# A DLRM tower on eight cores: the result turned into one row, and filler matmuls ahead of layer 1

## The chip, the cores and the metric

The kernel runs on the eight cores of one Trainium2 chip. Each core takes 64 of the 512 samples and runs the same program on its own share; nothing passes between cores. The metric is the device time of the slowest core, in microseconds (us), and a kernel's time is the median over its runs.

## What is computed

The reference gathers one row of 16 numbers from each of 39 tables for each sample, passes them through three layers of a compressed interaction network, sums each direct feature over the 16 numbers, and ends in a small multilayer perceptron:

```python
e = stack([tbl_f[ids[:, f]] for f in range(39)], axis=1)     # [512, 39, 16]
x0 = xk = e
for W, b in ((w0, b0), (w1, b1), (w2, b2)):
    z = relu(einsum('bhd,bkd,hks->bsd', x0, xk, W) + b)      # s = 128
    # layers 0 and 1: the first 64 rows are the next xk, the other 64 are direct
    # layer 2: all 128 rows are direct
logit = sum(concat(direct), axis=-1)                         # [512, 256]
h = relu(concat([logit, dense_ctx]) @ W_top1 + b_top1)       # [512, 512]
h = relu(h @ W_top2 + b_top2)                                # [512, 256]
y = h @ W_top3                                               # [512, 1]
```

## The kernel before, in words

A core's 64 samples are two chunks `c` of 32, so each matmul has 512 moving columns (16 numbers by 32 samples). The work is written out by hand on each engine, with semaphores between them, and no scheduler touches it.

- GpSimd (POOL) gathers the table rows with 20 indirect DMAs (line 269), ten for a chunk. VectorE (DVE) turns them into `xt[c]` (lines 408 to 413), with the field on the partition.
- TensorE (PE) spreads `xt[c]` by one-hot weights (`spread`, lines 494 and 503) into rotated layouts in PSUM, and ScalarE (ACT) copies these to `x0[c]` in pairs (line 302, semaphore `laid[c]`). `spread_item(c, 0)` writes the part for layer 0 and items 1 to 5 write two layouts each.
- A layer is a number of groups. DVE multiplies two layouts by the layer's input (line 438 or 443), and PE multiplies the products by weights and adds them up in the bank `z(s)` of the step `s` = (layer, chunk). A whole group (line 511) is a plain fp32 product of two matmuls, and the trace has two records for each fp32 matmul. A split group (lines 521, 522, 525) takes a high and a low part as fp32r, made by ACT (line 310) and by DVE or POOL (lines 449, 276).
- When a step's groups are done, ACT applies bias and ReLU from `z(s)` into the banks `xk(c)` (line 313, `kept` and `swapped`), from which the next layer's products are made.

`TURNS_OF` is the order of all 48 groups, one digit for the step of each. It begins `0000 2222 1 1 1 1`: the four groups of layer 0 for chunk 0, then four of layer 1 for chunk 0, then those of layer 0 for chunk 1. So PE has nothing of its own between the last group of step 0 and the first of step 2, for which ACT has to write `xk(0)` and DVE has to make the product. Behind the first of these groups (position 4) PE spreads items 0 to 2 of chunk 1, which need `xt[1]` from DVE, the six ReLU writes of `xk(0)` and a free bank 7; behind the next one come items 3 and 4, which need the bank pairs that ACT copies items 1 and 2 out of.

At two places PE issues matmuls whose results nobody reads. `keep_busy` (line 555) runs `WARM_UP` = 3 times at the program's start. `keep_warm` stands ahead of the first group of step 2 and runs `FILL` = 0 times, so it is there in the code but issues nothing:

```python
def keep_warm():
    nc.tensor.matmul(banks[:, 2, :], columns[:, 0:PART], xt[0][:, :], start=True, stop=True)
```

It is one fp32r matmul of 128 by 512 into bank 2, with the operands of `spread_item`. Bank 2 is the sum of step 2 (`Z_BANK`), which its first group starts afresh.

The end of the program: `last_direct` (ACT, line 338) and `last_sum` (DVE, line 456) finish the logits, PE multiplies them by W_top1 (lines 602, 606), ACT and DVE apply the ReLU in turns (lines 376, 483), and PE multiplies by W_top2 into `h2_sum`, 64 samples by 256 (lines 603, 609). One DVE instruction (line 485) takes ReLU, multiplies by W_top3 and sums each row, so that the 64 results stand in one column, one number on each of 64 partitions. SyncE (SP) waits for `y_ready`, writes them out with one DMA (line 256) and waits for its landing (line 257).

Of the kernel before, what the change touches and what calls it, by code (L numbers as in the profile page):

```python
# [8 lines left out]
CORES = 8  # L9
FULL_BATCH, FIELDS, DIM = 512, 39, 16  # L10
BATCH = FULL_BATCH // CORES
# [34 lines left out]
WHOLE_SLOTS, RAW_SLOTS, PART_SLOTS = 4, 5, 5  # L46

LAG = 2
WARM_UP, FILL = 3, 0
TOP_AFTER = 1  # L50

STEPS = [(layer, c) for layer in range(3) for c in range(CHUNKS)]
# [54 lines left out]
def tower(nc, A, out):  # L107
    fp32, fp32r, i32 = mybir.dt.float32, mybir.dt.float32r, mybir.dt.int32
    ALU, ACT, AXIS = mybir.AluOpType, mybir.ActivationFunctionType, mybir.AxisListType
    RELU = ACT.Relu  # L110

    with ExitStack() as ctx:  # L112
        def sb(name, shape, dt=fp32):
            return ctx.enter_context(nc.sbuf_tensor(name, shape, dt))

        def sem(name):
            return ctx.enter_context(nc.semaphore(name))
# [10 lines left out]
        ident = sb("ident", [PART, PART])  # L128
# [28 lines left out]
        bt2 = sb("bt2", [1, H2])  # L157
        wt3 = sb("wt3", [BATCH, H2])
        terms = sb("terms", [BATCH, H2])
        y = sb("y", [BATCH, 1])  # L160

        banks = ctx.enter_context(nc.psum_tensor("banks", [PART, 8, N], fp32))

# [5 lines left out]

        h1_sum = [banks[:, n, 0:BATCH] for n in (7, 0, 3, 4)]  # L170
        h2_sum = banks[0:BATCH, 1, 0:H2]

        ids_in = sem("ids_in")
        w0_in = sem("w0_in")
# [32 lines left out]
        h1_dve = sem("h1_dve")  # L207
        h2_done = sem("h2_done")
        ones_ready = sem("ones_ready")
        y_ready = sem("y_ready")  # L210
        written = sem("written")

# [24 lines left out]
        @block.sync  # L237
        def _(sp):
            sp.dma_start(ids[:, :, :], A["ids"]).then_inc(ids_in, 16)
            sp.dma_start(w_whole[0:ROWS0, 0:T0, :], A["w0"]).then_inc(w0_in, 16)  # L240
            sp.dma_start(w0_rev[:, :, :], A["w0_rev"]).then_inc(w0_in, 16)

            for layer in (1, 2):
                sp.dma_start(w_split[:, SPLIT_ENDS[layer - 1]:SPLIT_ENDS[layer], :], A[f"split{layer}"]).then_inc(split_in[layer], 16)
            for layer in (1, 2):
                if WHOLE_ENDS[layer] > WHOLE_ENDS[layer - 1]:
                    sp.dma_start(w_whole[:, WHOLE_ENDS[layer - 1]:WHOLE_ENDS[layer], :], A[f"whole{layer}"]).then_inc(whole_in[layer], 16)
            sp.wait_ge(gathered[0], 16 * GATHERS)
            sp.dma_start(wt1[:, :, :], A["wt1"]).then_inc(top_in, 16)
            sp.dma_start(wt1_dense[:, :], A["wt1_dense"]).then_inc(top_in, 16)  # L250
            sp.dma_start(wt2[:, :, :], A["wt2"]).then_inc(top_in, 16)
            sp.dma_start(dense[:, :], A["dense"]).then_inc(top_in, 16)
            sp.dma_start(bt2[:, :], A["bt2"]).then_inc(top_in, 16)
            sp.dma_start(wt3[:, :], A["wt3"].to_broadcast([BATCH, H2])).then_inc(top_in, 16)
            sp.wait_ge(y_ready, 1)
            sp.dma_start(out, y[:, :]).then_inc(written, 16)
            sp.wait_ge(written, 16)

        @block.gpsimd
# [119 lines left out]
        def _(dve):  # L379
# [102 lines left out]
                dve.wait_ge(h1_done, m + 1)  # L482
                nc.vector.tensor_scalar(h1[:, m, :], h1_sum[m], small[:, BT1 + m:BT1 + m + 1], 0.0, ALU.add, ALU.max).then_inc(h1_dve, 1)
            dve.wait_ge(h2_done, 1)
            nc.vector.scalar_tensor_tensor(out=terms[:, :], in0=h2_sum, scalar=0.0, in1=wt3[:, :], op0=ALU.max, op1=ALU.mult, accum_out=y[:, :]).then_inc(y_ready, 1)

        @block.tensor
        def _(pe):
# [120 lines left out]
                ins = nc.tensor.matmul(h2_sum, h1[:, t, :], wt2[:, t, :], start=False, stop=(t == H1 // PART - 1))  # L609
            ins.then_inc(h2_done, 1)  # L610


def build(given):
    nc = bass.Bass("TRN2", target_bir_lowering=False)
    aps = {name[len("in_"):]: nc.dram_tensor(name, list(shape), mybir.dt.from_np(dtype), kind="ExternalInput").ap() for name, (shape, dtype) in given.items()}
    out = nc.dram_tensor("out_y", [BATCH, 1], mybir.dt.float32, kind="ExternalOutput").ap()
    tower(nc, aps, out)
    return nc

# [65 lines left out]
```

## Time and profile before

| | us |
|---|---|
| runs of the kernel before | 127.4 median of 3 (126.43 to 128.66) |
| the profiled execution, device time | 128.15 |
| its span on the slowest core (core 1), first to last instruction | 126.3 |
| what lies around the span | 1.85 |
| spans of the eight cores | 123.1 to 126.3 |
| PE busy on core 1 | 95.0 (75%) |
| DVE, ACT, POOL busy on core 1 | 83.0, 60.7, 59.6 |

All stretches are in us from the start of a core's span. Records of engines carry the line of the kernel; an entry with a trailing q (SPq, DVEq) is the engine's queue of waits and DMA issues. PE's granted clock is given as a share of full speed: 1.00 is 2.4 GHz and 0.50 is 1.2 GHz.

### The profile page before, as it was taken

To read this page: it belongs to the slowest core of one execution; us is meant where nothing else is said; L and a number is where in the kernel's file an instruction comes from. 1 tells how busy PE (TensorE), PEld (TensorE's weight loads), DVE (VectorE), ACT (ScalarE), POOL (GpSimd) and SP (SyncE) were. 2 spreads that over 40 slices of the span, in tenths; PEclk is the share of its full clock that TensorE was granted. 3 is DMA by queue.
4 is the path that set the end of the run, shared out by engine and by line. 5 is a ranking of instruction groups with operands and counts; after the bars stand their busy time and mean duration, and the time that the engine had idled before them with its cause. 6 is when DMAs were issued, how large, how long until landed. Compare 5 with 4: busy or idle time off the path is not lost.

```text
span 126.3 us, 1220 instructions; the slowest of 8 cores (123.1 to 126.3 us)
## 1 busy us (share of the span) xinstructions
PE 95.0 (75%) x298; PEld 55.7 (44%) x298; DVE 83.0 (66%) x84; ACT 60.7 (48%) x73; POOL 59.6 (47%) x40
## 2 busy tenths in 40 slices
PE   0000039699909999999999999999999997998400
PEld 0000023264304554646746565486766685675100
DVE  0631350438149859994989999987999999933100
ACT  0007600077185736395779916669845783321000
POOL 2487798778000000069149250998467399400000
PEclk9999999999995999999999999999999999998555
DMA  2899800750000000000000000000000000000000
GB/s 29 220 316 299 253 13 5 180 200 8 3 0 3 0 0 0 0 3 5 0 0 0 0 0 0 0 0 5 3 0 0 0 0 3 0 0 0 0 0 0
DMA packets 2294, 4.88 MB, mean 39 GB/s; under 512 B 879, under 2 KB 1264, under 8 KB 2160
## 3 DMA queue, kind: packets, MB, share of 16 engines
q1 hardware_dynamic: 1504, 4.65, 12.0%
q0 software_dynamic: 640, 0.17, 2.2%
q8 instruction: 2, 0.03, 0.1%
q14 instruction: 4, 0.03, 0.1%
q10 hardware_dynamic: 144, 0.00, 0.1%
HBM read 4.82 MB, written 0.00 MB: 38 GB/s over the span
## 4 chain that ended last, share of the span: by engine, by line
PE 51%; POOL 11%; issue 9%; DVE 9%; ACT 5%; DMA 4%; POOLq 3%; DVEq 0%; ACTq 0%
PE banks L511 29%; POOL emb L269 9%; PE banks L525 5%; PE banks L503 5%; PE banks L521 4%; PE banks L522 4%; POOLq L112 3%; DVE raw L443 3%; PE banks L609 2%; DMA emb<-in_tables,rows 2%; ACT banks L313 2%; ACT high L310 2%; DMA ids<-in_ids 2%; DVE whole L438 2%; POOL low L276 2%
## 5 line engine op out<-in xcount | busy, mean ns | idle before, releaser
L276 POOL TENSOR_TENSOR low<-raw,high 128x1024 fp32r<-128x1024 f32 x14 | 36.8, 2647 | 40.1 <-ACT high L310 40.1
L511 PE MATMUL banks<-whole,w_whole 128*128 128x512 f32 (+1 forms) x92 | 43.1, 611 | 3.0 <-DVE whole L438 3.0
L310 ACT ACTIVATE high<-raw 128x1024 fp32r<-128x1024 f32 x24 | 25.2, 1056 | 17.4 <-DVE raw L443 16.9
L438 DVE TENSOR_TENSOR whole<-x,banks 128x1024 f32<-128x1024 f32 (+2 forms) x20 | 23.2, 1188 | 10.4 <-ACT banks L313 6.8
L443 DVE TENSOR_TENSOR raw<-x,banks 128x1024 f32<-128x1024 f32 x24 | 28.3, 1209 | 0.7 <-ACT banks L313 0.7
L511 PEld LDWEIGHTS banks<-whole,w_whole 128*128 128x128 f32 (+1 forms) x92 | 17.7, 195 | 21.8 <-issue 20.8
L269 POOL DMA_INDIRECT emb<-in_tables,rows x20 | 22.1, 1106 | 8.0 <-issue 5.1
L521 PE MATMUL banks<-high,w_high 128*128 128x512 f32 x48 | 22.3, 465 | 0.0
L522 PE MATMUL banks<-high,w_low 128*128 128x512 f32 x48 | 19.0, 395 | 0.0
L555 PE MATMUL banks<-w_whole,ident 120*128 120x512 f32 x6 | 5.5, 1083 | 17.8 <-DVE w_low L404 17.8
L313 ACT ACTIVATE banks<-banks,small 32x512 f32<-32x512 f32 (+1 forms) x24 | 15.5, 646 | 4.3 <-PE banks L511 2.6
L525 PE MATMUL banks<-low,w_high 128*128 128x512 f32 x48 | 15.5, 404 | 1.0 <-POOL low L276 1.0
L449 DVE TENSOR_TENSOR low<-raw,high 128x1024 fp32r<-128x1024 f32 x10 | 14.9, 1492 | 0.9 <-ACT high L310 0.8
L302 ACT ACTIVATE x<-banks 128x1024 f32<-128x1024 f32 x10 | 9.7, 1027 | 6.6 <-PE banks L494 3.7
L525 PEld LDWEIGHTS banks<-low,w_high 128*128 128x128 f32 x48 | 8.6, 188 | 4.7 <-issue 3.0
L521 PEld LDWEIGHTS banks<-high,w_high 128*128 128x128 f32 x48 | 9.1, 189 | 3.7 <-issue 1.9
L522 PEld LDWEIGHTS banks<-high,w_low 128*128 128x128 f32 x48 | 9.1, 189 | 3.7 <-issue 1.9
L555 PEld LDWEIGHTS banks<-w_whole,ident 120*128 120x128 f32 x6 | 1.8, 328 | 19.9 <-issue 19.9
L503 PE MATMUL banks<-xt,spread 128*128 128x512 f32 x20 | 7.4, 504 | 0.1
L404 DVE TENSOR_TENSOR w_low<-x,w_high 128x1024 fp32r<-128x1024 f32 (+1 forms) x2 | 3.5, 1759 | 4.9 <-ACT w_high L285 4.9
L285 ACT ACT_TABLE_LOAD x1 | 1.3, 1283 | 9.7 <-DMA x<-in_split 9.7
L503 PEld LDWEIGHTS banks<-xt,spread 128*128 128x128 f32 x20 | 4.6, 233 | 2.7 <-issue 2.0
(41 smaller groups left out, 40.4 us busy)
## 6 DMA issues: line engine op xcount, KB each, us to landing
x<-in_split SPq DMA_DIRECT2D x1, 1024.0 KB
wt<-in_wt SPq DMA_DIRECT2D x2, 512.0 KB
w_whole<-in_whole SPq DMA_DIRECT2D x1, 768.0 KB
x<-in_split SPq DMA_DIRECT2D x1, 512.0 KB, 7.2
w_whole<-in_w SPq DMA_DIRECT2D x1, 420.0 KB, 4.7
w_rev<-in_w_rev SPq DMA_DIRECT2D x1, 420.0 KB, 6.0
emb<-in_tables,rows POOLq DMA_INDIRECT x20
w_whole<-in_whole SPq DMA_DIRECT2D x1, 256.0 KB
```

What stands on the lines that cost most here:

```text
L269: pool.indirect_dma_start(emb[c][:, j * DIM:(j + 1) * DIM], None, A["tables"], bass.IndirectOffsetOnAxis(rows[:, c, j:j + 1], 0)).then_inc ...
L276: pool.tensor_tensor(low[0:m, n % PART_SLOTS, 0:u], raw[0:m, n % RAW_SLOTS, 0:u], high[0:m, n % PART_SLOTS, 0:u], ALU.subtract).then_inc(l ...
L310: act.activation(high[0:m, n % PART_SLOTS, 0:u], raw[0:m, n % RAW_SLOTS, 0:u], ACT.Copy).then_inc(high_ready, 1)
L313: act.activation(dst, z(s)[src_rows, :], RELU, bias=small[src_rows, BIAS + layer:BIAS + layer + 1]).then_inc(done, 1)
L438: nc.vector.tensor_tensor(whole[0:m, k % WHOLE_SLOTS, 0:u], lhs, rhs, ALU.mult).then_inc(whole_ready, 1)
L443: nc.vector.tensor_tensor(raw[0:m, k % RAW_SLOTS, 0:u], lhs, rhs, ALU.mult).then_inc(raw_ready, 1)
L449: nc.vector.tensor_tensor(low[0:m, n % PART_SLOTS, 0:u], raw[0:m, n % RAW_SLOTS, 0:u], high[0:m, n % PART_SLOTS, 0:u], ALU.subtract).then_ ...
L503: ins = nc.tensor.matmul(banks[:, at + u, :], columns[:, shift:shift + PART], xt[c][:, :], start=True, stop=True)
L511: ins = nc.tensor.matmul(z_sum, w_whole[0:m, WHOLE_AT[layer, t], :], whole[0:m, k % WHOLE_SLOTS, u], start=(start and u == 0), stop=(stop ...
L521: nc.tensor.matmul(z_sum, w_high[0:m, n, :], part, start=(start and u == 0), stop=False)
L522: nc.tensor.matmul(z_sum, w_low[0:m, n, :], part, start=False, stop=False)
L525: ins = nc.tensor.matmul(z_sum, w_high[0:m, SPLIT_AT[layer, t], :], low[0:m, k % PART_SLOTS, u], start=False, stop=(stop and u == len(tile ...
```

## The change

It has two parts that don't touch one another.

1. `FILL` goes from 0 to 11: eleven `keep_warm` matmuls into bank 2 on PE, between the last group of step 0 and the first group of step 2. They stand behind the wait for `laid[0]` and ahead of the wait for the product.
2. The 64 results leave as one row. The DVE instruction writes the column `y_column`; PE multiplies it with the identity into `y_row`, one partition of bank 2 with 64 numbers; DVE copies this to `y`, now 1 by 64; and the DMA writes one run of 256 bytes. The DRAM tensor becomes 1 by 64, and the host reshapes it.

```diff
-WARM_UP, FILL = 3, 0
+WARM_UP, FILL = 3, 11
...
-        y = sb("y", [BATCH, 1])
+        y_column = sb("y_column", [BATCH, 1])
+        y = sb("y", [1, BATCH])
...
+        y_row = banks[0:1, 2, 0:BATCH]
...
+        y_dots = sem("y_dots")
+        y_turned = sem("y_turned")
...
             sp.wait_ge(y_ready, 1)
-            sp.dma_start(out, y[:, :]).then_inc(written, 16)
+            sp.dma_start(out, y[0:1, :]).then_inc(written, 16)
             sp.wait_ge(written, 16)
...
             dve.wait_ge(h2_done, 1)
-            nc.vector.scalar_tensor_tensor(out=terms[:, :], in0=h2_sum, scalar=0.0, in1=wt3[:, :], op0=ALU.max, op1=ALU.mult, accum_out=y[:, :]).then_inc(y_ready, 1)
+            nc.vector.scalar_tensor_tensor(out=terms[:, :], in0=h2_sum, scalar=0.0, in1=wt3[:, :], op0=ALU.max, op1=ALU.mult, accum_out=y_column[:, :]).then_inc(y_dots, 1)
+            dve.wait_ge(y_turned, 1)
+            nc.vector.tensor_copy(y[:, :], y_row).then_inc(y_ready, 1)
...
             ins.then_inc(h2_done, 1)
 
+            pe.wait_ge(y_dots, 1)
+            nc.tensor.matmul(y_row, y_column[:, :], ident[0:BATCH, 0:BATCH], start=True, stop=True).then_inc(y_turned, 1)
...
-    out = nc.dram_tensor("out_y", [BATCH, 1], mybir.dt.float32, kind="ExternalOutput").ap()
+    out = nc.dram_tensor("out_y", [1, BATCH], mybir.dt.float32, kind="ExternalOutput").ap()
```

PE's row before, from the spread of chunk 0 to the second group of layer 1 (x is the number of matmuls):

```order
L503 MATMUL banks<-xt,spread 128x512 x10
L511 MATMUL banks<-whole,w_whole 128x512 x9
L494 MATMUL banks<-xt,spread_left 120x512
L503 MATMUL banks<-xt,spread 128x512 x4
L511 MATMUL banks<-whole,w_whole 128x512 x2
L503 MATMUL banks<-xt,spread 128x512 x4
L511 MATMUL banks<-whole,w_whole 128x512 x8
```

The same place in the changed kernel, whose lines are 4 to 6 further down (L509 is the spread, L517 the whole groups, L574 is `keep_warm`):

```order
L509 MATMUL banks<-xt,spread 128x512 x10
L517 MATMUL banks<-whole,w_whole 128x512 x7
L574 MATMUL banks<-xt,spread 128x512 x11
L517 MATMUL banks<-whole,w_whole 128x512 x2
L500 MATMUL banks<-xt,spread_left 120x512
L509 MATMUL banks<-xt,spread 128x512 x4
L517 MATMUL banks<-whole,w_whole 128x512 x2
L509 MATMUL banks<-xt,spread 128x512 x4
```

The nine matmuls of whole groups are the seven of layer 0 and the first two of layer 1; the eleven stand between them, and nothing else on PE is moved there.

PE's last rows in the changed kernel; before, the row ended with the four matmuls by `h` (L609 there, L615 here):

```order
L531 MATMUL banks<-high,w_high 128x512 x2
L608 MATMUL banks<-dense,wt_dense 128x64 x4
L609 MATMUL banks<-bt,ones 64x256
L612 MATMUL banks<-logits,wt 128x64 x4
L615 MATMUL banks<-wt,h 64x256 x4
L619 MATMUL banks<-ident,y_column 1x64
```

One matmul with an output of 1 by 64 is new at the end, and DVE has one copy of 1 by 64 behind its last instruction.

## Rows read from the trace of the kernel before

**Rows 1.** The page: busy tenths and granted clock in 40 slices of 3.16 us, core 1.

```profile
PE   0000039699909999999999999999999997998400
...
DVE  0631350438149859994989999987999999933100
...
PEclk9999999999995999999999999999999999998555
```

**Rows 2.** Waits of PE, core 1: us in total, times, longest.

```profile
PE banks L511 <- DVE whole L438: 3.0, 1, 3.0
...
PE banks L525 <- POOL low L276: 1.0, 2, 0.7
```

**Rows 3.** The chain of waits, core 1: start us, us, what.

```profile
33.59 1.30 PE banks L511 x3
...
36.54 1.23 DVE whole L438
37.77 0.14 issue
37.91 3.45 PE banks L511 x4
41.36 0.23 PE banks L494
41.59 0.93 PE banks L503 x4
42.52 1.72 PE banks L511 x4
44.23 0.93 PE banks L503 x4
45.17 5.15 PE banks L511 x12
```

**Rows 4.** The chain of waits, core 4, the same place.

```profile
37.50 3.75 PE banks L511 x4
...
46.22 3.86 PE banks L511 x9
```

**Rows 5.** The chain of waits, core 0, the same place.

```profile
37.40 2.69 PE banks L511 x4
...
44.78 5.58 PE banks L511 x13
```

**Rows 6.** PE in windows of 4 us, core 4: stretch, length, busy, granted clock, DMA, GB/s.

```profile
32.00:36.00 4.00, 2.47 (x6) 1.00 0.02 2
36.00:40.00 4.00, 2.50 (x3) 0.60 0.00 0
40.00:44.00 4.00, 4.00 (x9) 0.54 0.00 2
44.00:48.00 4.00, 4.00 (x13) 1.00 0.00 0
```

**Rows 7.** Timeline of DVE and ACT beside it, core 1: start, us, engine, line.

```profile
26.02 4.69 ACT L302 ACTIVATE x<-banks 128x1024 f32<-128x1024 f32 x5 [3.72 <-PE banks L494]
...
38.37 1.32 ACT L313 ACTIVATE banks<-banks,small 32x512 f32<-32x512 f32 x2
...
39.36 3.48 DVE L438 TENSOR_TENSOR whole<-x,banks 128x1024 f32<-128x1024 f32 x3
...
41.68 0.60 ACT L296 ACTIVATE left<-banks 120x512 f32<-120x512 f32 x1 [2.00 <-PE banks L494]
...
42.21 1.94 ACT L302 ACTIVATE x<-banks 128x1024 f32<-128x1024 f32 x2
```

**Rows 8.** The cores: span and mean granted clock.

```profile
core 0: 124.2 us, clock 0.971
core 1: 126.3 us, clock 0.946
...
core 4: 125.9 us, clock 0.958
```

**Rows 9.** The end of the chain, core 1.

```profile
114.22 0.14 issue
114.35 1.08 PE banks L606 x8
115.43 3.01 PE banks L609 x8
...
118.54 0.42 DVE terms L485
```

**Rows 10.** The end of the timeline, core 1.

```profile
114.86 0.76 ACT L376 ACTIVATE h<-banks,small 128x64 f32<-128x64 f32 x2 [1.47 <-PE banks L606]
115.09 0.28 DVE L483 TENSOR_SCALAR h<-banks,small 128x64 f32<-128x64 f32 x1 [0.89 <-PE banks L606]
...
119.04 0.50 SPq L256 DMA_DIRECT2D out_y<-y  x1
```

**Rows 11.** DMA issues, core 1: the last number is us from issue to landing.

```profile
small<-in_small ACTq DMA_DIRECT2D x1, 3.5 KB, 2.2
ids<-in_ids SPq DMA_DIRECT2D x1, 15.0 KB, 2.4
...
out_y<-y SPq DMA_DIRECT2D x1, 0.2 KB, 7.0
```

**Rows 12.** DMA from 120.0 to 121.0 us, core 1: busy tenths in 40 slices of 0.025 us.

```profile
DMA  0000001223100110000000000000000000000000
...
DMA packets 80, 0.00 MB, mean 0 GB/s; under 512 B 80, under 2 KB 80, under 8 KB 80
```

**Rows 13.** ScalarE's ReLU writes (L313): shortest, median and longest ns, first and last start.

```profile
L313 ACT ACTIVATE banks<-banks,small x24: 642/646/652, 35.0 to 88.8; 32x512 f32<-32x512 f32 x16, 64x512 f32<-64x512 f32 x8
```

More of the change, by code:

```diff
@@ L683 @@
     result = _run(nc, in_maps, core_ids=list(range(CORES)))
-    return _np.concatenate([result.results[core]["out_y"] for core in range(CORES)], axis=0)
+    return _np.concatenate([result.results[core]["out_y"].reshape(BATCH, 1) for core in range(CORES)], axis=0)
```

## The prediction

> **What bounds the kernel now.** I began with the page's slices [rows 1]. PE is busy in nine tenths or more of almost every slice from 38 to 110 us, with one hole at about 35 us, and its granted clock shows one 5 in the slice behind that hole. The waits of PE [rows 2] give the hole a name and a size: one wait of 3.0 us for the first product of layer 1. Apart from it PE hardly waits, since its waits for POOL are 1.0 us in all. DVE is nearly as full from 60 us on, so I need evidence that it lets PE come earlier.
>
> The chain of waits shows what follows the hole [rows 3]. On core 1 PE ends layer 0 at 33.59 + 1.30 = 34.89 and goes on at 37.91. Its next four records take 3.45 us, where the same four take 1.72 us a little later. So they run at 1.2 GHz instead of 2.4. Core 4 has the same hole, and its clock reads 0.60 and 0.54 in the eight us behind it, then 1.00 [rows 6]. In the chain of core 0 the four take 2.69 us [rows 5], so there the clock fell while they ran. From the restart to the same point (the long L511 stretch) core 1 takes 45.17 - 37.91 = 7.26, core 0 takes 7.38 [rows 5] and core 4 takes 8.72 [rows 4].
>
> The last view is the end of the chain and of the timeline. DVE ends the result at 118.54 + 0.42 = 118.96 [rows 9], SP issues the output at 119.04 [rows 10], and it lands 7.0 us later [rows 11], although it carries 256 bytes. All its 80 packets move between 120.15 and 120.40 [rows 12]. So 1.1 us pass before the first packet, 0.25 with them and 5.6 with nothing to be seen but the wait for the write to be confirmed. Nothing runs beside it.
>
> **Part 1, the fill.** It removes nothing. It adds eleven fp32r matmuls of the spread's form. At full clock four of them take 0.93 [rows 3], so one is 0.233 and eleven are 2.56 us. They start at 34.89, as their other wait (`laid[0]`, ACT's copies of chunk 0, which end at 26.02 + 4.69 = 30.7 [rows 7]) is over, and end at 37.45. The product is ready for PE at 37.91, so they lie in the hole with 0.46 to spare, and cost nothing as long as each takes under 0.275. If the clock were low from the first one on, they would take twice 2.56 = 5.1, end at 40.0 and hold the group up by 2.1 us. The clock reads 1.00 up to 36.00 on core 4 [rows 6], and the fill begins at once, so I take the full rate.
>
> Queued behind the fill on PE is the first group of step 2 and all else. ACT's ReLU writes and DVE's product run beside it. They don't get slower beside a writing PE: the 24 ReLU writes take 642 to 652 ns wherever they stand [rows 13], and the first ones run against an idle PE, the others against a full one.
>
> What it gives back, on core 1 from the restart at 37.91. Four records of L511 at 1.72 end at 39.63. Spread item 0 now has to wait for ACT's last ReLU write, which ends at 38.37 + 1.32 = 39.69 [rows 7]; with the 0.14 from a release to PE's start [rows 3] it begins at 39.83. This is what is late next, and it costs 0.2. Then 0.23 and 0.93 of spread (40.99), 1.72 of L511 (42.71; its product is ready at 39.36 + 3.48 / 3 = 40.52 [rows 7]) and 0.93 of spread (43.64). For the last of these ACT must have copied items 1 and 2: 0.60 for item 0 from 40.16 and 1.94 for two pairs [rows 7] give 42.7, and PE wants the second bank pair at 43.18. So the long L511 stretch begins at 43.64 and not at 45.17, which is 1.53 earlier and 5.73 behind the restart. On core 4 it is 8.72 - 5.73 = 3.0.
>
> Does the rest move with it? From that point to the span's end core 0 takes 124.2 - 44.78 = 79.4 and core 4 takes 125.9 - 46.22 = 79.7 [rows 4, 5, 8], though core 4 had lost 1.3 us more in between. Had DVE been what bounds the rest, core 4 would have caught up. So the gain passes through, at least down to core 0's delay, and I take the next 1.5 us to pass too; for that no row is direct evidence. Core 1 takes 81.1; its L609 took 3.01 for eight [rows 9], and the clock is 5 in the last slices [rows 1], so a second fall of the clock costs it about 1.1 to 1.4. The fill is 75 us ahead of that and doesn't change it, and it can hit any core.
>
> The slowest core sets the time. With 5.73 and 79.7, core 1 comes to 37.91 + 85.4 = 123.3, or to 124.8 with its fall at the end, while core 4 comes to 122.9 and core 0 to 122.8. Gain of part 1: 126.3 - 124.8 = 1.5 us, and 3.0 where the slowest core has no fall at the end.
>
> **Part 2, the row.** It adds three steps behind 118.96. PE starts 0.14 after a DVE release [rows 9]. A matmul of 64 fp32 columns until a reader of its bank starts: L606 starts at 114.35 and ACT's h at 114.86 [rows 9, 10], 0.51. DVE's copy from PSUM: 0.28, as the ReLU of 128 by 64 [rows 10]. Together 0.93. The wait to SP is as before. If PE's clock is low there, as on core 1, its part grows by up to 0.5; if the small copy is shorter, the sum is 0.8. I take 0.93 out of 0.8 to 1.5.
>
> It removes the landing of 64 runs of 4 bytes and has one of 256 bytes in its place, whose price no row shows. From above it is 7.0, if the confirmation of a write to HBM takes what it takes whatever is written. From below it is the quickest small DMA, 2.2 [rows 11]. That one and the 2.4 of `ids` have 128 runs of 28 and 120 bytes, are not slow for their many runs, and go the other way. What is peculiar to the output is that all 64 small writes go to the same 256 bytes of HBM; 5.6 us over 64 is 0.09 each, which is what writes to one place that are done one after the other would look like. I take 2.5, near the 2.4, and keep 2.0 to 4.0 for the likeliest case. Gain: 7.0 - 2.5 - 0.93 = 3.6 us.
>
> The Trainium skill bears on this at two places. "DMA: Bandwidth & Descriptors", section "Anatomy of one DMA", puts the fixed cost of one DMA at about 2.0 us, most of it the write's confirmation, HBM being the slowest target; by that, an estimate from its figure, part 2 would save 7.0 - 2.0 - 0.93 = 4.1, and the 7.0 of the trace is not what it describes. The same page's "Specifications" says that transfers under 512 bytes are read, modified and written, which holds for the row of 256 too, so one such access would stay where 64 were; no run here shows its price yet.
>
> **The sum.** On the profiled execution 126.3 - 1.5 - 3.6 = 121.2 of span, and with the 1.85 around it 123.0. That execution took 128.15, 0.75 above the median of the runs, 127.4. Taken off, this gives 122.3 us. Where the slowest core has no fall of the clock at the end, it is 123.3 - 3.6 + 1.85 = 121.6.
>
> **The rivals.**
> - *The landing stays long.* The 5.6 us are then the confirmation of any write to HBM after a long rest of the queue. For it: the packets themselves take only 0.25 [rows 12]. Against it: 256 bytes written 7 us slow against 2.2 to 2.4 for larger ones, and 64 writes to one place are peculiar. Landing at 7.0: part 2 costs 0.93 and the time is 127.4 - 1.5 + 0.9 = 126.8. Landing at 4.5: 124.3.
> - *The clock falls all the same.* If what PE does in the fill doesn't hold the clock, part 1 gives nothing and the time is 127.4 - 3.6 = 123.8; if it falls inside the fill, a few matmuls at 0.465 instead of 0.233 push the first group too, up to 2.1 us: 125.9. Against it: the spread and layer 0 from 24 to 35 us, where the same kind of matmul runs, keep the clock [rows 1].
> - *The rest doesn't follow PE.* DVE is nine tenths busy from 60 us on [rows 1]. If it takes back all of part 1, the time is 123.8 as well.
> - *The clock falls later and longer.* PE has then no rest between 24 and 112 us. If that makes the chip take the clock back in the dense part, each us at 1.2 GHz costs 0.5. The gain of 5.1 is gone after 10.2 such us and the kernel is 2% slower after some 15. With 20 it comes to 127.4 - 5.1 + 10 = 132.3. Against it: the clock stays at full through 60 dense us on every slice [rows 1], and core 1's fall comes in the sparse end. This is the case on the other side.
>
> **How the numbers follow.** The forecast has 0.83; its own range is 120.5 to 124.3 (landing 2.0 to 4.0, a fall at the end or none, part 1 worth 1.5 to 3). The long landing has 0.08, half of it at 126.8 and half about 124.5 to 125. The clock that falls or the rest that doesn't follow has 0.06 (123.8 to 125.9). The clock that falls later has 0.03 (up to 132.3). Two per cent of 127.4 is 2.5 us, about what a measurement of this kernel can tell from no change: faster than 124.9 is the forecast and about half of the second and most of the third case, 0.89; slower than 129.9 is 0.02; the rest is 0.09. A range of 120.4 to 125.0 leaves out about 0.12.
>
> **What would show each step.** Right: PE's records of L574 take about 0.23 and end before the product's release, the wait in front of L517 shrinks from 3.0 to under 0.6, its first four records take 1.72 on all eight cores, the granted clock has no 5 near 40 us, and the long L517 stretch starts 5.7 behind the restart. At the end about 0.9 lies between the end of the sum and SP's issue, and the output lands in about 2.5 us. Wrong: a landing near 7, L574 at 0.46, or PE waits for DVE or POOL at 60 to 110 us that are not there before.

## The result, and the profile after

The changed kernel takes 121.46 us (median of 4 runs, 121.24 to 122.02) against 127.41 before, a ratio of 0.958 with a 95% interval of 0.949 to 0.966. The forecast was 122.3. Medians are over all runs of a kernel, while ratios and their intervals leave out the runs in which some cores stood in a slower state, so the two can differ by some tenths of a per cent. The profiled execution took 121.24 us, with a span of 119.6 on core 5, now the slowest, and 1.64 around it.

The page of the changed kernel, granted clock in 40 slices of 2.99 us; the 5 of [rows 1] behind the hole is gone, and a 5 stands near the end:

```profile
PEclk9999999999999999999999999999999999999959
```

PE's waits, core 5, which answer to [rows 2]: 3.0 us in front of the first product of layer 1 have become 0.5, and the new matmul at the end waits for DVE.

```profile
PE banks L531 <- POOL low L280: 1.0, 2, 0.7
PE banks L619 <- DVE terms L489: 0.7, 1, 0.7
...
PE banks L517 <- DVE whole L442: 0.5, 1, 0.5
```

The timeline of PE on core 0 has the fill, then the first group of layer 1. Eleven records in 3.12 us, the first to start 3.60 ahead of the group's start at 36.48. That first one starts beside the last matmul of layer 0; from the second to the eleventh they start every 0.23 us, on all eight cores:

```profile
32.88 3.12 PE L574 MATMUL banks<-xt,spread 128*128 128x512 f32 x11
36.48 1.96 PE L517 MATMUL banks<-whole,w_whole 128*128 128x512 f32 x4 [0.47 <-DVE whole L442]
```

The chain of waits of core 5 behind it, to be laid beside [rows 3]. The product ends at 36.93 and PE starts 0.14 later, as before, so the fill does not hold it up, and the long L517 stretch starts at 43.14, 6.08 behind the restart, against 7.26 on core 1 before. The eight cores take 6.06 to 6.08 now; before they took 7.26 to 8.72.

```profile
35.70 1.23 DVE whole L442
36.93 0.14 issue
37.06 1.95 PE banks L517 x4
39.02 0.08 issue
39.10 0.46 PE banks L500
39.56 0.93 PE banks L509 x4
40.49 1.72 PE banks L517 x4
42.21 0.93 PE banks L509 x4
43.14 6.87 PE banks L517 x16
```

The end of the same chain, which answers to [rows 9]. From the end of the sum at 116.96 + 0.44 = 117.40 the transposing matmul and the copy take until SP's issue at 118.19. L612 and L615 take 4.6 us here; at full clock they take 1.08 and 1.89.

```profile
112.26 1.20 PE banks L612 x8
113.46 3.40 PE banks L615 x8
...
116.96 0.44 DVE terms L489 x2
117.39 0.14 issue
117.53 0.28 PE banks L619 x2
...
117.91 0.21 DVE y L491
```

The timeline of SP and its waits, which answer to [rows 10, 11]. The wait for the landing ends 0.25 + 0.9 = 1.15 us after the issue, where it was 7.0.

```profile
118.19 0.25 SPq L260 DMA_DIRECT2D out_y<-y  x1
```

```profile
SPq L261 <- DMA out_y<-y: 0.9, 1, 0.9
```

The DMA from 118.0 to 119.0 us on core 5, for [rows 12]: two packets in place of 80.

```profile
DMA packets 2, 0.00 MB, mean 0 GB/s; under 512 B 2, under 2 KB 2, under 8 KB 2
```

So each part did what it was meant to at its own place. What I had not expected is the end. Windows of two us on core 5 (stretch, length, busy, granted clock, DMA, GB/s) show the clock at 1.2 GHz from 113 to 116.5 us:

```profile
110.00:112.00 2.00, 1.92 (x12) 1.00 0.00 0
112.00:114.00 2.00, 1.74 (x10) 0.77 0.04 8
114.00:116.00 2.00, 2.00 (x6) 0.50 0.00 0
116.00:118.00 2.00, 1.11 (x5) 0.88 0.00 0
```

This fall stands on four of the eight cores (0, 3, 5 and 7, whose L615 takes 2.88 to 3.48), and these four are the four slowest, 119.0 to 119.6, against 117.1 to 118.4 for the others. In the trace of before, two cores had it (1 and 5). The cores that kept their clock ran the same instructions and were no busier: cores 1, 2 and 6 read 1.64 or 1.65 us busy from 110 to 112, core 0, which fell, 1.66.

The new account of the profiled executions, slowest core against slowest core, is this. The restart of PE came 0.85 earlier for reasons of the start (37.06 against 37.91). The fill gave 1.18 (7.26 less 6.08). The landing gave 5.9 (7.0 less 1.15), and the steps for the row took 0.7 (0.79 between the end of the sum and the issue, against 0.08). The fall at the end took 0.5 more than on core 1 before (1.20 + 3.40 against 1.08 + 3.01). That is 0.85 + 1.18 + 5.9 - 0.7 - 0.5 = 6.7, which is 126.3 less 119.6. The first term is luck: it belongs to neither part of the change, and the restarts of the eight cores lie between 35.55 and 37.91 before and between 36.21 and 37.45 now.

### The profile page after: what moved, and what is told of

The parts are those of the page before. It is cut to its first block, busy times and chain, and to the rows that moved or that the text cites. A ratio compares the mean times of both kernels' runs of the same rounds, so it can differ in the third digit from the quotient of the medians.

```text
span 119.6 us, 1249 instructions; the slowest of 8 cores (117.1 to 119.6 us)
## 1 busy us (share of the span) xinstructions
PE 95.8 (80%) x311; PEld 56.8 (47%) x311; DVE 83.1 (69%) x85; ACT 60.7 (51%) x73; POOL 58.5 (49%) x40
## 4 chain that ended last, share of the span: by engine, by line
PE 57%; DVE 11%; issue 9%; ACT 7%; DMA 7%; POOLq 3%; POOL 2%; SPq 1%; DVEq 0%; ACTq 0%
PE banks L517 29%; DMA x<-in_split 7%; PE banks L531 5%; PE banks L527 5%; PE banks L528 5%; PE banks L561 5%; PE banks L509 4%; POOLq L112 3%; DVE raw L447 3%; DVE w_low L408 3%; PE banks L615 3%; ACT banks L317 2%; ACT high L314 2%; DVE whole L442 2%; POOL low L280 2%
## 5 line engine op out<-in xcount | busy, mean ns | idle before, releaser
L517 PE MATMUL banks<-whole,w_whole 128*128 128x512 f32 (+1 forms) x92 | 41.6, 593 | 0.5 <-DVE whole L442 0.5
L517 PEld LDWEIGHTS banks<-whole,w_whole 128*128 128x128 f32 (+1 forms) x92 | 17.2, 189 | 18.3 <-issue 17.3
L273 POOL DMA_INDIRECT emb<-in_tables,rows x20 | 21.0, 1052 | 7.7 <-issue 5.1
L509 PE MATMUL banks<-xt,spread 128*128 128x512 f32 x20 | 6.6, 443 | 0.5 <-issue 0.5
L509 PEld LDWEIGHTS banks<-xt,spread 128*128 128x128 f32 x20 | 3.7, 194 | 3.3 <-issue 2.8
```

Source lines behind the costliest of these rows:

```text
L273: pool.indirect_dma_start(emb[c][:, j * DIM:(j + 1) * DIM], None, A["tables"], bass.IndirectOffsetOnAxis(rows[:, c, j:j + 1], 0)).then_inc ...
L509: ins = nc.tensor.matmul(banks[:, at + u, :], columns[:, shift:shift + PART], xt[c][:, :], start=True, stop=True)
L517: ins = nc.tensor.matmul(z_sum, w_whole[0:m, WHOLE_AT[layer, t], :], whole[0:m, k % WHOLE_SLOTS, u], start=(start and u == 0), stop=(stop ...
```

## The experiments

Theory: the row saves the slow landing of 64 neighbouring words, and the fill saves the low clock behind the hole, but part of it is given back at the end. Rivals were a landing that is short for another reason than the neighbours, and a fall at the end that has nothing to do with what PE does there.

### One part at a time

**e1, the row alone.** Edit to the changed kernel:

```diff
-WARM_UP, FILL = 3, 11
+WARM_UP, FILL = 3, 0
```

> Only part 2 (the row), no fill. If the two parts are independent, the clock falls behind the hole near 35 us as before on all eight cores, the long L511/L517 stretch starts 7.3 to 8.7 us behind the restart, the output lands about 1.2 us after its issue, and the time is that of the changed kernel plus what the fill gives, 1.2 to 3 us: 122.6 to 124.5. If the fill is also what makes the clock fall at the end on so many cores, fewer cores than three have L615 at 3.4 us here, and the time is nearer to 122.

122.35 us (median of 4), ratio 0.958 (0.946 to 0.970) to the kernel before, 127.19 there. All eight cores fall in the hole again. Core 6, the slowest, in the chain of waits; from restart to the long stretch it takes 44.65 - 37.25 = 7.40:

```profile
37.25 3.59 PE banks L517 x4
...
44.65 5.58 PE banks L517 x13
```

Only cores 5 and 6 fall at the end (L615 at 2.88 and 2.87). By the medians 4.8 of the 5.9 us are the row's; by the ratios, 0.958 with and without the fill, all of it is. So what the fill gives to the whole kernel is not told from nothing here.

**e2, the fill alone.** Edit to the kernel before:

```diff
-WARM_UP, FILL = 3, 0
+WARM_UP, FILL = 3, 11
```

> Only part 1 (the fill), the output as a column of 64. If the parts are independent: no fall of the clock near 38 us on any core, the column lands 6.3 to 7.0 us after its issue, and the time is that of the changed kernel plus 5.1 (7.34 less 2.21 behind the end of the sum): 126.0 to 127.0. If the fill alone brings the falls at the end, three or more cores show L609 at 3.0 to 3.5 us; if the row has to do with them, two or fewer do.

126.14 us (median of 10), ratio 0.996 (0.991 to 1.001): 1.05 us by the medians and 0.5 by the ratio, which the interval does not tell from nothing. No core falls in the hole, the column lands 5.8 to 6.7 us after its issue on the eight cores, and six of eight cores fall at the end. Core 7 is the slowest, with 5.4 us for what takes 2.97 at full clock:

```profile
111.76 1.79 PE banks L606 x8
113.55 3.62 PE banks L609 x8
```

So the fill saves 1.2 to 2.6 us of each core in the middle, and the slowest core gives back up to 2.4 of it at the end.

**e11, the changed kernel once more.**

> The changed kernel once more, beside the run above on the same chip: 121.2 to 122.0, with a fall of the clock at the end on about half of the cores in each run.

121.58 us (median of 5), ratio 0.957 (0.949 to 0.965). Five of eight cores fall at the end. In both profiles of the changed kernel the cores with a mean clock under 0.99 are just those that fall at the end. Counted by that mark, it is 18 of 32 cores in the first four runs and 23 of 40 here, 41 of 72.

### What holds the clock at the end

**e3, three fillers at the end.** Edit to the changed kernel, with `TAIL_FILL = 3`:

```diff
             nc.tensor.matmul(h2_sum, ones[:, :], bt2[:, :], start=True, stop=False)
+            for _ in range(TAIL_FILL):
+                nc.tensor.matmul(banks[:, 6, :], columns[:, 0:PART], xt[0][:, :], start=True, stop=True)
             pe.wait_ge(summed, 5)
```

> The changed kernel with three more fillers of 128 by 512 into bank 6 on PE, behind the bias matmul of h2 and ahead of the wait for the last logits. Nothing else is moved. Theory 1: the clock falls at the end because PE has only small matmuls there (64 columns) from 110 us on; three fillers use the idle 0.4 to 0.7 us, L615 then takes 1.9 on more cores, and the slowest core is down by up to 1.5 us: 120.0. Theory 2: the fall comes from the waits behind L612 and the fillers are too early or too few: the same falls, 121.5, or up to 0.3 more as the fillers push L612 by a little.

121.89 us (median of 4, 119.49 to 123.11), too wide apart for an interval, but the cores tell more. Only 6 of 32 have a mean clock under 0.99, and in the run of 119.49 none has. Not even all six are falls at the end: of the three in the profile, cores 3 and 5 fall there, and core 2 falls at 24.8 us, before layer 0, and keeps its clock at the end. One core that still falls is enough for the full time, since the slowest sets it. In the chain of core 5, which fell, the small matmuls by dense (L609) stand ahead of the fillers (L612 here):

```profile
110.88 1.03 PE banks L609 x8
...
112.48 0.89 PE banks L612 x3
...
114.32 3.41 PE banks L618 x8
```

**e5 and e6, the small matmuls moved, with five fillers and with none.** Edit to the changed kernel, on top of that of e3, with `TAIL_FILL` 5 and 0 and `DENSE_AT = 42`:

```diff
             pe.wait_ge(ones_ready, 1)
-            for m in range(H1 // PART):
-                nc.tensor.matmul(h1_sum[m], wt1_dense[:, m * PART:(m + 1) * PART], dense[:, :], start=False, stop=False)
...
+                if x == ORDER[DENSE_AT]:
+                    for i in range(H1 // PART):
+                        nc.tensor.matmul(h1_sum[i], wt1_dense[:, i * PART:(i + 1) * PART], dense[:, :], start=False, stop=False)
                 wait_low(pe, x)
```

> The changed kernel with the four matmuls by dense moved from the end into the wait for POOL's low part of group 42 (0.66 us, they take 1.0), and five fillers of 128 by 512 into bank 6 behind the bias matmul of h2. If the falls of the clock at the end come from the sparse matmuls of 110 to 113 us, nearly every core keeps its clock: L615 at 1.9 us on eight of eight or close to it, against 14 of 32 executions of a core in the changed kernel, and the time is 119.5 to 120.3. If they come from something else, as many falls as before and 121.5 to 122.

> The same move of the four matmuls by dense, but no fillers: PE stands idle at the end for about 1 us more. If the move alone were what helps, it is as quick as the one with five fillers. If the fillers are what holds the clock, the end falls on as many cores as in the changed kernel or more (half of them and up) and the time is 121.3 to 122.2.

With five fillers: 119.91 us (median of 4, 119.79 to 120.35), ratio 0.942 (0.938 to 0.946). None of 32 cores has a mean clock under 0.99. With none: 122.17 us, ratio 0.960 (0.956 to 0.964), and 24 of 32 cores have. Both kernels ran on one chip, beside each other. (The expectation of e5 speaks of 14 of 32 for the changed kernel; the count is 18.) The chain of e5 on core 1, its slowest, where L613 are the fillers:

```profile
111.56 1.36 PE banks L613 x5
112.92 0.08 issue
113.00 1.08 PE banks L616 x8
114.08 1.89 PE banks L619 x8
```

and its windows, with the clock at 2.4 GHz throughout:

```profile
112.00:114.00 2.00, 1.92 (x12) 1.00 0.04 8
114.00:116.00 2.00, 1.95 (x9) 1.00 0.00 0
```

The same two groups of matmuls in e6 on core 3, its slowest:

```profile
112.12 1.92 PE banks L616 x8
114.04 3.62 PE banks L619 x8
```

The five fillers end 0.08 before the matmuls by the logits start, so they cost nothing. The moved matmuls hide in the waits for POOL: PE has no wait for POOL left in the list of its waits. This is the version that beats both kernels, and it differs from e6 in the fillers alone. So it is shown that what PE does in the about 1.4 us ahead of the logits decides how often the clock falls behind them: 0 of 32 against 24 of 32. Whether it is the number of the fillers, their size or the shorter pause that holds the clock was not taken apart, nor why without them some cores fall and others don't.

**e10, the same without the fill in the hole.** Edit to e5:

```diff
-WARM_UP, FILL = 3, 11
+WARM_UP, FILL = 3, 0
```

> The version with the matmuls by dense moved and five fillers at the end, but without the eleven in the hole. All eight cores fall in the hole and none at the end: if each core then only loses what the hole costs (7.4 to 7.6 from restart to the long stretch in place of 6.1), it is 1.2 to 1.6 us above the version with both, 121.1 to 121.6, and that difference is what the fill is worth once nothing is given back at the end. If the hole's fall costs nothing by then, 119.9.

121.38 us (median of 5), ratio 0.953 (0.944 to 0.962), and 119.91 with the fill: by the medians the fill is worth 1.5 us once nothing is given back, by the ratios 1.4. The two ran on different chips, each beside the kernel before, and their intervals (0.938 to 0.946 and 0.944 to 0.962) just touch. I had expected all eight cores to fall in the hole, and not all do. In the profile, of a run of 122.98, cores 4 and 6 keep their clock, and core 6 takes 6.11 from restart to the long stretch; core 5 falls for longer than the others and takes 46.39 - 37.64 = 8.75. No core in it falls at the end.

**e7, five fillers in the hole.** Edit: `FILL = 5`.

> The changed kernel with 5 fillers instead of 11 in the hole: they take 1.17 of 3.03 us, so 1.86 stay idle. If any idle stretch of the hole's kind lets the clock fall, some or all cores show their first four records of L517 above 2.0 us; if only a stretch near 3 us does, all eight keep 1.95 as with 11.

120.99 us in the one run. Cores 1, 3 and 6 fall in the hole (3.38, 2.66 and 3.22 for the first four records of L517) and the other five don't (1.95 and 1.96). So with five fillers, which leave 1.9 to 2.4 us idle, three of eight cores fell; with the 3.0 and more of before, e1 and e10 it was 22 of 24; and with eleven fillers, which leave 0.5 to 1.8, none of the 64 cores in the eight profiles. None of the three falls at the end, and three of the other five do.

The other profiles with the old end go the same way. Of the 19 cores that fell in the hole (before, e1, e7) 4 fell at the end as well; of the 29 that did not (after, e2, e11, e7) 18 fell at the end. In e8 and e9 below, whose program is that of the changed kernel up to the output, it is 11 of 16.

These are few cores of several kernels, but the mean clocks of all runs bear it out. In each kernel the profile shows which level of the mean clock goes with a fall at the end: in e2 0.970 and less, against 0.984 and more without one; before, 0.947 and less against 0.957 and more; in e1 0.965 against 0.985 and more. Counted by it, e2 has one on 55 of 80 cores and the kernel before, run beside it on the same chip, on 16 of 104; e2 differs from it in the fill alone. The changed kernel has 41 of 72, and e1, without the fill, 8 of 32. So the fill brings more falls at the end. Why is open: no run here tells what in it does so.

### What made the landing long

**e8 and e9, twelve stores behind the output.** Both add to the changed kernel six stores from SP, each waited for, into a scratch tensor in HBM. They leave nothing out; with six more stores their own time of 150.13 and 147.17 us is not to be compared. Each has one run. Edit, with the stores in a list:

```diff
             sp.wait_ge(written, 16)
+            for n, (dst, src) in enumerate(stores):
+                sp.dma_start(dst, src, allow_slow_non_contiguous=True).then_inc(written, 16)
+                sp.wait_ge(written, 16 * (n + 2))
```

> The changed kernel with six more stores from SP behind the output, one at a time, each waited for, into a scratch tensor in HBM: (1) the 64 numbers as a column into 64 neighbouring words, (2) the same column into 64 words 4 KB apart, (3) the row as one run of 256 bytes, (4) 64 partitions with 256 bytes each, 4 KB apart, (5) 64 partitions with 16 bytes each, neighbouring, 1 KB in all, (6) as (1). Theory 1 (many writes to one place are done one after the other): (1) and (6) land 6 to 7 us after their issue, (2), (3) and (4) 1.2 to 2.5 us, (5) in between. Theory 2 (a store from 64 partitions over 16 queues is slow to be confirmed, wherever it goes): (1), (2), (4), (5) and (6) all 6 to 7, only (3) short. Theory 3 (small pieces are slow wherever they go): (1), (2), (5), (6) long, (3) and (4) short. Theory 4 (a long rest of the queue is what costs): all six land in under 2.5 us.

The timeline of SP in e8, core 0. The time of a store is from its issue to the next one's:

```profile
119.38 0.46 SPq L270 DMA_DIRECT2D scratch<-y_column  x1
...
132.33 0.45 SPq L270 DMA_DIRECT2D scratch<-y_column  x1
...
134.02 0.22 SPq L270 DMA_DIRECT2D scratch<-y  x1
...
135.14 0.45 SPq L270 DMA_DIRECT2D scratch<-terms  x1
...
136.88 0.45 SPq L270 DMA_DIRECT2D scratch<-terms  x1
...
138.56 0.45 SPq L270 DMA_DIRECT2D scratch<-y_column  x1
```

The column into neighbouring words takes 12.95 (core 0), and from 6.2 to 12.2 on the other seven; the same column into words 4 KB apart takes 1.69; the row 1.12; 64 rows of 256 bytes 1.74 (3.1 and 3.2 on two of the other cores); 64 neighbouring pieces of 16 bytes 1.68; and the column again about 7.1, as the last wait ends at 145.7. The rest of the queue doesn't matter, nor the 64 partitions, nor small pieces as such. That leaves theory 1, with the one surprise that pieces of 16 bytes are already quick. That the writes are done one after the other is a reading of it; the stores show only what is slow.

> As the first run of stores, with other six: (1) the row as one run of 256 bytes, (2) the column into 64 words 64 bytes apart, (3) 32 bytes apart, (4) 16 bytes apart, (5) 64 partitions with 8 bytes each, neighbouring, 512 bytes in all, (6) the column into 64 neighbouring words. The first run gave 1.1 us for the row, 1.7 for words 4 KB apart and for neighbouring pieces of 16 bytes, and 7 to 13 for neighbouring words. Theory 1a (what costs is how many writes fall into one block of 64 bytes: 16 in the slow case, 4 in the quick one of 16 bytes): (2) 1.7, (3) about as (2), (4) 1.7 to 2, (5) with 8 in a block in between, 2 to 4, (6) 6 to 13. Theory 1b (what costs is a piece shorter than some 16 bytes beside another): (5) as slow as (6). Theory 4 (only the first column store after a rest is slow): (6) under 2.5.

The same view of e9, core 0:

```profile
119.72 0.22 SPq L270 DMA_DIRECT2D scratch<-y  x1
120.82 0.47 SPq L270 DMA_DIRECT2D scratch<-y_column  x1
...
122.52 0.45 SPq L270 DMA_DIRECT2D scratch<-y_column  x1
124.22 0.45 SPq L270 DMA_DIRECT2D scratch<-y_column  x1
127.74 0.45 SPq L270 DMA_DIRECT2D scratch<-terms  x1
132.64 0.45 SPq L270 DMA_DIRECT2D scratch<-y_column  x1
```

| store of 64 pieces | core 0 | core 4 | core 7 |
|---|---|---|---|
| 4 bytes, 64 apart | 1.70 | 1.70 | 1.72 |
| 4 bytes, 32 apart | 1.70 | 1.70 | 1.70 |
| 4 bytes, 16 apart | 3.52 | 3.35 | 1.71 |
| 8 bytes, neighbouring | 4.90 | 6.85 | 3.57 |

Over all eight cores the words 16 bytes apart take 1.7 (three cores) to 3.7, and the pieces of 8 bytes 3.5 to 7.7; theory 1a had put them at 1.7 to 2 and at 2 to 4. The column into neighbouring words, last, takes some 8.9 us on core 0. So the time falls as the small pieces start 4, 8, 16 and 32 bytes apart, and from 32 on there is nothing left to save. The distance is not all: pieces of 4 bytes 16 apart and pieces of 16 bytes both start every 16 bytes, and the first are slow on five of eight cores and the second on none. In all these runs eight cores store at about the same time; whether the column is as slow when one core stores alone was not tried.

## Why the prediction was right or wrong

- **The bound and the hole.** Right. The hole is PE's wait for the first product, the fill of eleven lies inside it with 0.46 to 1.14 to spare, and no core falls behind it. The fill at 0.233 each was right too. The first four records of L517 read 1.95 on all cores and not 1.72, at a granted clock of 1.00.
- **What the fill gives back on a core.** The step was right and the gain put 0.35 too high: from restart to the long stretch it is 6.08 and not 5.73. Spread item 0 does wait for the last ReLU write, as forecast, but behind this pause its record takes 0.46 instead of 0.23 [rows 3], and on core 5 it starts at 39.10, 0.25 behind the end of that write at 38.85, where I had put 0.14.
- **The rest moves with PE.** Right. From the long stretch to the end of the sum core 0 took 117.42 - 44.78 = 72.64 before, and core 1, which doesn't fall at the end, takes 114.96 - 42.29 = 72.67 after. DVE gave nothing back.
- **"The fill is 75 us ahead of that and doesn't change it."** This step failed. The fall at the end came on two of eight cores without the fill and on four to six of eight with it (16 of 104 against 55 of 80 over all runs of e2 and the kernel beside it), and as the slowest core sets the time, every run of the changed kernel has one that fell. With the end held at full clock (e5 against e10) the fill is worth 1.4 to 1.5 us; without, 0.5 to 1.05 (e2, by ratio and by medians) or nothing to 0.9 (the changed kernel against e1, by ratio and by medians, not on the same chip), which no interval tells from nothing. I had put 1.5 on it, or 3.0 where the slowest core doesn't fall.
- **The three steps of the row.** Right: 0.93 forecast, 0.7 measured, as the small copy takes 0.21 and not 0.28 and PE's matmul 0.38 to DVE's start instead of 0.51.
- **The landing.** The cause, many small writes to one place, was right as far as e8 and e9 show it, and the size too cautious. I took 2.5 and put 2.0 as the bound of the likeliest case; it is 1.15, below both. The nearest rows were loads of 128 runs with 2.2 and 2.4 us [rows 11]. A store of one run has two packets in place of 80, and e8 shows even 64 runs apart landing in 1.7. This term gave 1.35 more than forecast and hides what the end took back.
- **The sum.** The 121.6 for a slowest core without a fall leaves in the 0.75 that the line before it takes off; on the same footing it is 120.8.
- **The Trainium skill, weighed.** "DMA: Bandwidth & Descriptors", section "Anatomy of one DMA", has about 2.0 us fixed, by a fit on DMAs that GpSimd issues; SP's store of 256 bytes took 1.15 here, and the measurement decides. That transfers under 512 bytes are read, modified and written (its "Specifications") speaks of the row as well, which landed in 1.15 all the same; of the 4-byte writes only those close to each other are slow, up to 13 us.
- **The rivals.** The long landing and the rest that doesn't follow are out. The clock that falls all the same is out for the hole. The clock that falls later did come, not in the dense part but in the sparse end, for some 3 to 5 us and not for 10. From 30 to 100 us no core with eleven fillers has a fall, 64 cores in all.

The median comes out 0.8 below the forecast, and that it is so near is luck in part: two sizes missed in opposite directions. The row was put at 3.6 us and gave 4.8 (e1, by medians); the fill was put at 1.5 or more and gave at most 1.05 with the end as it is. In the profiled execution 0.85 us of an earlier restart came on top, which the forecast does not have.

## What to carry to other kernels

A result that leaves as one word on each of many partitions into neighbouring words of HBM cost 5 to 6 us more than a row at the very end, where nothing hides it; one small matmul and a copy that turn it into a row cost 0.7. Fillers held TensorE's clock over an idle stretch of 3 us here on every core, and cost nothing as they ended before its release, but look at every stretch of few or small matmuls behind it, too, on all cores: the slowest core sets the time, so a gain comes through only when the last core keeps its clock. A store's landing is worth a probe of its own, several stores in one kernel, since nearby rows of loads bound it badly.

## What the runs showed of the hardware that was not expected

- 64 writes of 4 bytes to neighbouring words of HBM take 6 to 13 us to be confirmed; 32 bytes apart they take 1.7, and one run of 256 bytes 1.1.
- The clock fell to 1.2 GHz on four cores of the changed kernel although PE was busy 1.7 to 2.0 of the two us from 110 to 112 by the profile, in part with small matmuls; with five matmuls of 128 by 512 between these and the logits, and the small ones by dense moved away, it fell on none of 32.
- A core whose clock fell at 38 us fell at 113 us in 4 of 19 cases, one that had not in 18 of 29; and the fill alone took the falls at the end from 16 of 104 cores to 55 of 80. The cause is open.
